# Normalization and gate of five sequences moved into attention's last sequence, expert weights split in its tail, last outputs split per head

## The chip, the cores and the metric

The kernel runs on one core of one Trainium2 chip. The metric is the device time of one execution in microseconds; three runs of the kernel before gave 1638.28, 1641.35 and 1638.28, median 1638.28. All times below are microseconds unless marked ns.

## The reference, cut to what matters

Two layers work on `h`, 8 sequences of 512 tokens with 128 features. Layer 0 (embedding, a long convolution, recurrent experts) is not touched. Layer 1 is attention and then a gated mixture of 8 experts, each on a layer norm of `h`:

```
h = h + attention(layernorm(h))        # 8 heads of 64, w_q, w_k, w_v, w_out, b_out
h = h + experts(layernorm(h)):
    p = softmax(relu(x @ gw1 + gb1) @ gw2 + gb2)        # 128 -> 64 -> 8
    w, idx = top_k(p, 2);  w = softmax(w)               # two experts for each token
    out = sum over e of combine[:, e] * (gelu(x @ we1[e] + be1[e]) @ we2[e] + be2[e])
```

All 8 experts are computed for all tokens; `combine` is zero for those not chosen. A product is taken from two f16 parts of each operand (high and low), as three matmuls: hence the many "split" steps, in which a high part is a cast and a low part is the value minus the high part.

## The kernel before, in words

`attention` is one block of instructions in which every engine runs its own queue and waits on semaphores. It goes through the sequences b = 0 to 7. A sequence has 32 steps (`STEPS_A`: 8 heads by 4 chunks of 128 keys). In a step PE multiplies the scores of step n + 2 (L1269, L1270) and the values of step n - 1 (L1340), ACT takes two exponentials of the scores (L1394, an f32 `prob`; L1395, its f16 high part) and POOL the low part, `prob` minus the high part (L1410). After every fourth step DVE finishes a head: `head_output`, a reciprocal (L1480) and a product (L1482). What else there is to do is spread over the 32 steps by hand, in the table that `background_tasks` writes: the projections, maxima and shifts of the sequence ahead (`AHEAD`: qk, v, max, shift), and of the sequence behind (`BEHIND`) the split of its outputs (`split` L1459, `split_low` L1462), their transposes (`turn` on PE L1315, `turned` on ACT L1386) and the output projection (`out`: PE L441, then DVE adds it to `model_h` L1467 and takes statistics L1470). Sequence 7 is the last: it has nothing ahead. Its own outputs have no sequence behind which they could go, and are split, turned and projected in a tail after its last step. PE's `values` of a head wait until DVE has finished the head two before (`o_ready`), ACT's exponentials until PE has taken the values four steps before (`av_done`).

`gated_experts` is the next block. It first loads its parameters and expert weights (SP, L1568 to L1572), turns the statistics of all 32 tiles of 128 tokens into a mean and a factor (DVE L1903 to L1913, a square root on ACT L1745), normalizes sequences 0 to 2 (`center` L1813, `high` on ACT L1703, `normalized_low` L1818), turns them on PE (L1604, taken by ACT L1707), runs their gate (hidden product, relu L1713, logits L1620, `score` L1829, then `shift`, `probabilities`, `take_best` twice, `share`: L1836 to L1875), and splits the weights of each expert (ACT L1696, L1697; DVE L1823, L1824). Then come 64 units, one for a sequence and an expert: `up` (PE, 6 matmuls of 512), `gelu` and a scaled copy (ACT L1736, L1741), `low` (DVE L1879), `down` (PE, 24 matmuls of 128) and `add` (DVE L1891). After the eighth expert of a sequence comes a bias product (L1660) and `add_bias` (L1899). Between units, at the places that `TURN_UNIT`, `SHIFT_UNIT`, `PICK_UNIT` and `SHARE_UNIT` give, PE, ACT and DVE turn and gate sequences 3 to 7, which POOL normalizes (L1798 to L1802), in two groups: 3, 4, 5 (12 tiles) and 6, 7 (8 tiles).

## Time and profile before

| | |
|---|---|
| median of three runs | 1638.28 |
| the profiled execution, its own time | 1637.13 |
| its span, first to last instruction | 1635.3 |
| attention, from its first matmul to the last statistics | 918.70 to 1400.04 |
| its sequence 7, head 7 of sequence 6 to its own head 7 on DVE | 1345.61 to 1387.15 |
| experts, from DVE's first instruction to the end | 1401.37 to 1635.3 |
| busy over the span | PE 85%, DVE 82%, ACT 64%, POOL 27% |

The chain of waits of the page says little of attention, as its cores of work are loops; the stretches have to be read from the busy times by window and from the timeline. In the timeline a row's first number is the start and the second how long it lasted (for "xN" the N together); what stands in brackets is idle time of the engine just before, and what ended it. Instructions of one engine overlap a little: the distance from one start to the next is what an instruction takes of its engine.

### The profile page before, as it was taken

What the parts mean: (1) busy time and instruction counts of PE and PEld (TensorE: products, weight loads), DVE (VectorE), ACT (ScalarE), POOL (GpSimd) and SP (SyncE); (2) the same over time, 40 slices, a digit from 0 to 9 for tenths busy, and PEclk for the clock granted to TensorE, in tenths of its full rate; (3) what the DMA queues carried; (4) which work ended last, traced back from release to release, by engine and by line L of the source; (5) the groups of instructions that cost most, each with busy time, mean ns of one, the idle gap of its engine ahead of it and who ended that gap; (6) DMA issues with size and microseconds to landing.
All of it is one profiled execution on the core that took longest, in us unless ns stands there. A gap on an engine that the chain in (4) does not pass through costs nothing. (4 is left out here: it accounts for less than half of the span.)

```text
span 1635.3 us, 29886 instructions
## 1 busy us (share of the span) xinstructions
PE 1385.6 (85%) x10956; PEld 767.7 (47%) x10956; DVE 1341.6 (82%) x2303; ACT 1038.6 (64%) x1370; POOL 436.1 (27%) x347
## 2 busy tenths in 40 slices
PE   0477357999999999999999488888988987598998
PEld 0332323444444444444444135555654654366766
DVE  8976769999999999998999667886786773587888
ACT  2120656666666565665666248888887988588886
POOL 7343200000000000000000337766675778230000
PEclk9989589999999999999999669999999999799999
DMA  3001221111011010110110221332033210100000
GB/s 93 16 0 40 81 47 41 30 33 29 25 26 22 25 26 21 26 26 20 26 26 2 69 54 46 70 79 60 22 78 79 48 32 2 54 8 8 14 15 14
DMA packets 64408, 58.61 MB, mean 36 GB/s; under 512 B 10321, under 2 KB 60305, under 8 KB 64273
## 3 DMA queue, kind: packets, MB, share of 16 engines
q1 hardware_dynamic: 63248, 54.64, 14.3%
q0 software_dynamic: 1024, 2.10, 0.5%
q8 instruction: 93, 1.52, 0.4%
q14 instruction: 43, 0.34, 0.1%
HBM read 29.25 MB, written 2.23 MB: 19 GB/s over the span
## 5 line engine op out<-in xcount | busy, mean ns | idle before, releaser
L841 PE MATMUL lstm_ps<-lstm_masked_x,routing_weight_parts 128*128 128x512 f16 x1488 | 362.1, 381 | 25.6 <-DVE lstm_masked_x L980 24.4
L914 ACT ACTIVATE lstm_gates<-lstm_ps,lstm_bias 128x1024 f32<-128x1024 f32 x248 | 272.6, 1108 | 161.7 <-PE lstm_ps L846 150.7
L1410 POOL TENSOR_TENSOR att_prob_parts<-att_prob,att_prob_parts 128x512 f16<-128x512 f32 x256 | 307.7, 1207 | 144.2 <-ACT att_prob_parts L1395 141.4
L846 PE MATMUL lstm_ps<-lstm_hidden_parts,routing_weight_parts 128*128 128x512 f16 x1344 | 326.6, 379 | 0.0
L1394 ACT ACTIVATE att_prob<-att_psS,att_prob_gain 128x512 f32<-128x512 f32 x256 | 189.1, 739 | 76.4 <-PE att_psS L1270 74.9
L841 PEld LDWEIGHTS lstm_ps<-lstm_masked_x,routing_weight_parts 128*128 128x128 f16 x1488 | 143.2, 98 | 194.1 <-DVE lstm_masked_x L980 27.8
L846 PEld LDWEIGHTS lstm_ps<-lstm_hidden_parts,routing_weight_parts 128*128 128x128 f16 x1344 | 131.5, 98 | 158.6
L1403 POOL MEMSET att_k_hi_ones<- 1x4096 f16 x2 | 7.0, 3504 | 738.4 <-POOLq L56 738.4
L1395 ACT ACTIVATE att_prob_parts<-att_psS,att_prob_gain 128x512 f16<-128x512 f32 x256 | 189.5, 740 | 0.0
L1447 DVE TENSOR_REDUCE att_max<-att_psM 128x1 f32<-128x512 f32 x256 | 162.9, 685 | 18.8 <-PE att_psM L1299 17.2
L1340 PEld LDWEIGHTS att_psV<-att_v_ones,att_prob_parts 128*128 128x128 f16 x3072 | 126.7, 99 | 87.8 <-POOL att_prob_parts L1410 40.4
L1340 PE MATMUL att_psV<-att_v_ones,att_prob_parts 128*128 128x65 f16 x3072 | 139.5, 196 | 10.8 <-POOL att_prob_parts L1410 10.0
L1299 PE MATMUL att_psM<-att_k_parts,att_q_twice 128*128 128x512 f16 x256 | 99.2, 420 | 32.5 <-DVE att_max L1447 21.7
L441 PE MATMUL ffn_psY<-ffn_w_parts,ffn_gelu_parts 128*128 128x128 f16 x1536 | 96.2, 219 | 10.1 <-DVE ffn_gelu_parts L1879 10.0
L441 PEld LDWEIGHTS ffn_psY<-ffn_w_parts,ffn_gelu_parts 128*128 128x128 f16 x1536 | 89.8, 98 | 28.9 <-DVE ffn_gelu_parts L1879 17.8
L1269 PE MATMUL att_psS<-att_q_twice,att_k_parts 128*128 128x512 f16 x256 | 100.1, 391 | 1.8 <-DMA att_q_lo_shift<-att_shiftT 1.3
L1270 PE MATMUL att_psS<-att_q_lo_shift,att_k_hi_ones 65*128 65x512 f16 x256 | 101.2, 395 | 0.0
L441 PE MATMUL ffn_psH<-model_xT,ffn_w_parts 128*128 128x512 f16 x384 | 94.7, 383 | 7.2 <-ACT ffn_gelu L1736 5.7
L925 ACT ACTIVATE lstm_hidden_parts<-lstm_hidden 128x1024 f16<-128x1024 f32 x64 | 67.6, 1056 | 51.6 <-DVE lstm_hidden L1000 51.6
L919 ACT ACTIVATE lstm_tanh_cell<-lstm_cell 128x1024 f32<-128x1024 f32 x64 | 67.7, 1057 | 50.7 <-DVE lstm_cell L993 38.1
L1005 DVE TENSOR_TENSOR lstm_hidden_parts<-lstm_hidden,lstm_hidden_parts 128x1024 f16<-128x1024 f32 x64 | 78.5, 1226 | 16.7 <-ACT lstm_hidden_parts L925 16.4
L1891 DVE SCALAR_TENSOR_TENSOR model_h<-ffn_psY,ffn_combine,model_h 128x128 f32<-128x128 f32 x256 | 72.0, 344 | 23.2 <-PE ffn_psY L441 23.2
(309 smaller groups left out, 2212.4 us busy)
## 6 DMA issues: line engine op xcount, KB each, us to landing
lstm_mask<-mask_rows SPq DMA_DIRECT2D x128, 128.0 KB, 3.9
att_q_twice<-att_qk SPq DMA_DIRECT2D x64, 128.0 KB, 2.4
att_k_parts<-att_qk SPq DMA_DIRECT2D x64, 128.0 KB, 2.4
att_q_lo_shift<-att_qk SPq DMA_DIRECT2D x32, 128.0 KB, 2.4
att_k_hi_ones<-att_qk SPq DMA_DIRECT2D x32, 128.0 KB, 2.4
scores_expert_weights<-in_Wi SPq DMA_DIRECT2D x8, 256.0 KB, 4.2
scores_expert_weights<-in_Wh SPq DMA_DIRECT2D x8, 256.0 KB, 4.1
ffn_w<-in_we SPq DMA_DIRECT2D x16, 128.0 KB, 2.4
```

Source lines behind the costliest of these rows:

```text
L441: last = pe.matmul(out, stationary(a), moving(b), start=start and n == 0, stop=stop and n == len(pairs) - 1, **options)
L841: last = T.matmul(ps[:, (n - 1) % BANKS, k, :], wp[:, e, a, g * D:(g + 1) * D], xm[:, u % 2, k, b, :], start=x == 0, stop=first and x == 2)
L846: last = T.matmul(ps[:, (n - 1) % BANKS, k, :], wp[:, e, a, GD + g * D:GD + (g + 1) * D], hp[:, e, k, b, :], start=False, stop=x == 2)
L914: A.activation(gates[:, g, :, :], ps[:, (n - 1) % BANKS, :, :], ACT.Tanh if g == CELL else ACT.Sigmoid, bias=bias[:, at:at + 1], scale=1.0 ...
L1269: T.matmul(psS[:, n % 3, :], KS[:, p, h, keys], QS[:, p, h, :], start=True, stop=False)
L1270: T.matmul(psS[:, n % 3, :], K2[0:HEAD + 1, p, h, keys], Q2[0:HEAD + 1, p, h, :], start=False, stop=True).then_inc(s_full, 1)
L1299: T.matmul(psM[:, j % 2, :], QS[:, p, h, c * P:(c + 1) * P], KS[:, p, h, :], start=True, stop=True).then_inc(max_full, 1)
L1340: last = T.matmul(psV[:, h % 2, i * (HEAD + 1):(i + 1) * (HEAD + 1)], pp[:, n % 4, a, i * P:(i + 1) * P], V1[:, p, v, c, h, :], start=(c = ...
L1394: A.activation(prob[:, n % 4, :], psS[:, n % 3, :], ACT.Exp, scale=HEAD ** -0.5, bias=gain[:, 0:1]).then_inc(p_full, 1)
L1395: A.activation(pp[:, n % 4, HI, :], psS[:, n % 3, :], ACT.Exp, scale=HEAD ** -0.5, bias=gain[:, 0:1]).then_inc(p_ready, 1)
L1410: nc.gpsimd.tensor_tensor(pp[:, n % 4, LO, :], prob[:, n % 4, :], pp[:, n % 4, HI, :], ALU.subtract).then_inc(p_lo, 1)
L1447: V.tensor_reduce(mx[:, j:j + 1], psM[:, j % 2, :], AX.X, ALU.max).then_inc(max_done, 1)
```

## The change

The memory of the gate and of the expert weights is set up before attention (class `Gate`; `qk` and `q_twice`, buffers of attention, are handed over to it: expert weights lie where `qk` was, gate scores where `q_twice` of even sequences was). Six small parameter loads go out at attention's start, and ACT splits the gate's first weight before its first projection. In sequence 7, a third kind of task (`GATING`) normalizes sequences 0 to 4 on DVE, turns them on PE and runs their gate as one group of 20 tiles. The expert weights are loaded by SP in sequence 7. DVE splits each head's output of sequence 7 right after the head, into the free `Q2`. In the tail ACT splits the weights of all experts high and DVE those of experts 0 to 3 low; transposes 1 and 3 go to another PSUM bank, from which DVE takes them. In `gated_experts` the units begin at once, statistics are taken for sequences 6 and 7 alone (its first two waits are those), and one group (5, 6, 7) is gated between units.

```diff
+GATE_GROUPS = ((0, 1, 2, 3, 4), (5, 6, 7))
+FIRST_NORM = (1, 5, 10, 14, 18)
 def background_tasks():
+    tasks[0].append(("moments", 0))
+    tasks[1].append(("rstd", 0))
+    for s in range(EARLY):
+        for kind, later in ("norm", 0), ("turn_norm", 3), ("take", 4), ("hidden", 5), ("relu", 6), ("logits", 8), ("score", 8):
+            tasks[FIRST_NORM[s] + later].append((kind, s))
+    for kind, at in ("scores_shift", 27), ("scores_exp", 27), ("first", 28), ("second", 29), ("gap_exp", 29), ("share", 31):
+        tasks[at].append((kind, 0))
...
-            sequence(SEQS - 1, 1, False, True)
+            sequence(SEQS - 1, 1, False, True, gating=True)
             step(SEQS, 0, 0)
-            for kinds, tiles in (("split", "split_low"), range(CHUNKS)), (("turn", "turned"), (0, 1)), (("out",), (0,)), (
-                    ("turn", "turned"), (2,)), (("out",), (1,)), (("turn", "turned"), (3,)), (("out",), (2, 3)):
+            for kind, j in (("expert", 0), ("expert", 1), ("expert", 2), ("turn", 0), ("turned", 0), ("turn", 1), ("turned", 1), ("out", 0), ("expert", 3), ("turn", 2),
+                            ("turned", 2), ("out", 1), ("turn", 3), ("turned", 3), ("out", 2), ("expert", 4), ("expert", 5), ("expert", 6), ("expert", 7), ("out", 3)):
...  SP
+            for to, name in ((gate.w1, "gw1"), (gate.b1, "gb1"), (gate.w2, "gw2"), (gate.b2, "gb2"), (gate.rank, "rank"), (gate.expert_b1, "be1")):
+                sp.dma_start(to[:, :], d[name]).then_inc(gate_in, 16)
...  ACT, ahead of its whole schedule
+            act.wait_ge(gate_in, 96)
+            A.activation(gate.w1_parts[:, HI, :], gate.w1[:, :], ACT.Copy, scale=W_SCALE_ROUTER).then_inc(gate_hi, 1)
...  ACT tasks
+                if kind == "moments":
+                    act.wait_ge(var_ready, 1)
+                    gate.deviation(A, KNOWN).then_inc(std_ready, 1)
...  DVE tasks
+                if kind == "norm":
+                    for c in range(CHUNKS):
+                        last = V.tensor_scalar(norm[:, j % 2, c, :], H[:, t, :], gate.mean[:, t:t + 1], gate.var[:, t:t + 1], ALU.subtract, ALU.mult)
+                    V.tensor_copy(norm_parts[:, j % 2, HI, :], flat).then_inc(norm_hi, 1)
+                    V.tensor_tensor(norm_parts[:, j % 2, LO, :], flat, norm_parts[:, j % 2, HI, :], ALU.subtract).then_inc(norm_lo, 1)
+                if kind == "take":
+                    V.tensor_copy(XT[:, j, :, :].rearrange("p a n -> p (a n)"), norm16).then_inc(xt_ready, 1)
...  DVE head_output
+                if is_last(b):
+                    V.tensor_copy(op_last[:, HI, :, here], O[:, p, :, here]).then_inc(last_hi, 1)
+                    V.tensor_tensor(op_last[:, LO, :, here], O[:, p, :, here], op_last[:, HI, :, here], ALU.subtract).then_inc(last_lo, 1)
...  gated_experts
-TURN_UNIT = {3: 3, 7: 4, 11: 5, 29: 6, 33: 7}
-SHIFT_UNIT, PICK_UNIT, SHARE_UNIT = {16: 1, 38: 2}, {18: 1, 40: 2}, {23: 1, 45: 2}
+TURN_UNIT = {5: 5, 9: 6, 13: 7}
+SHIFT_UNIT, PICK_UNIT, SHARE_UNIT, ROWS_UNIT = 19, 21, 26, (1, 28)
```

The first place at which instructions move is DVE's queue in sequence 7. Before, from its first head to the next there stand only heads and splits of sequence 6 (`att_o_parts`):

```order
L1480 RECIPROCAL att_reciprocal<-att_psV 128x4
L1482 TENSOR_TENSOR att_o<-att_psV,att_reciprocal 128x4x64
L1459 CAST att_o_parts<-att_o 128x512
L1462 TENSOR_TENSOR att_o_parts<-att_o,att_o_parts 128x512
L1459 CAST att_o_parts<-att_o 128x512
L1480 RECIPROCAL att_reciprocal<-att_psV 128x4
```

Of the changed kernel this is one round of the same queue, from head 2's end to head 3 (`att_k_parts` and `att_k_hi_ones` hold `norm` and its two parts, `att_q_lo_shift` the parts of the last outputs, `gate_q_twice` the scores):

```order
L1753 TENSOR_TENSOR att_o<-att_psV,att_reciprocal 128x4x64
L1760 CAST att_q_lo_shift<-att_o 128x4x64
L1762 TENSOR_TENSOR att_q_lo_shift<-att_o,att_q_lo_shift 128x4x64
L1726 COPY model_xT<-att_psM 128x1024
L1715 TENSOR_SCALAR att_k_parts<-model_h,gate_statistics 128x128 x4
L1721 CAST att_k_hi_ones<-att_k_parts 128x512
L1723 TENSOR_TENSOR att_k_hi_ones<-att_k_parts,att_k_hi_ones 128x512
L1751 RECIPROCAL att_reciprocal<-att_psV 128x4
```

Where DVE had two instructions for a head (and for four heads a few splits), it has two more for the head, seven for a normalization with its take, and a score.

The second place is PE's start of `gated_experts`. Before, transposes and the gate of sequences 0 to 2 stand around and between the first two `up`:

```order
L1604 MATMUL ffn_psT<-model_ident,ffn_norm_parts 128x128 x16
L441 MATMUL ffn_psG<-model_xT,ffn_gw_parts 64x512 x3
L1604 MATMUL ffn_psT<-model_ident,ffn_norm_parts 128x128 x8
L441 MATMUL ffn_psH<-model_xT,ffn_w_parts 128x512 x6
L1620 MATMUL ffn_psG<-ffn_gw,ffn_gate_hidden 128x8 x4
```

After the change the first three `up` and the first `down` follow one another (`gate_qk` is where the expert weights lie):

```order
L441 MATMUL ffn_psH<-model_xT,gate_qk 128x512 x18
L441 MATMUL ffn_psY<-gate_qk,ffn_gelu_parts 128x128 x24
L441 MATMUL ffn_psH<-model_xT,gate_qk 128x512 x6
L1853 MATMUL ffn_psT<-model_ident,gate_q_twice 128x128 x4
L441 MATMUL ffn_psY<-gate_qk,ffn_gelu_parts 128x128 x24
```

What was ahead of the first `up` is gone from this block and stands in sequence 7 of attention.

## Rows read from the trace of the kernel before

**Rows 1.** Busy time by window: us, busy (x instructions), PE clock, DMA.
```profile
1345.00:1387.00 42.00, 33.64 (x534) 20.36 (x530) 15.72 (x33) 39.40 (x65) 38.17 (x32) 1.00 0.01 2
1401.30:1436.50 35.20, 17.98 (x108) 10.20 (x108) 22.68 (x71) 24.39 (x42) 10.65 (x10) 0.76 0.23 62
```
**Rows 2.** Timeline of DVE and POOL in sequence 7.
```profile
1345.61 0.17 DVE L1480 RECIPROCAL att_reciprocal<-att_psV 128x4 f32<-128x4 f32 x1
...
1347.11 1.53 DVE L1462 TENSOR_TENSOR att_o_parts<-att_o,att_o_parts 128x512 f16<-128x512 f32 x1
1348.56 1.37 DVE L1459 CAST att_o_parts<-att_o 128x512 f16<-128x512 f32 x1
1345.64 5.31 POOL L1410 TENSOR_TENSOR att_prob_parts<-att_prob,att_prob_parts 128x512 f16<-128x512 f32 x4 [0.32 <-ACT att_prob_parts L1395]
1369.52 4.62 POOL L1410 TENSOR_TENSOR att_prob_parts<-att_prob,att_prob_parts 128x512 f16<-128x512 f32 x4 [0.92 <-ACT att_prob_parts L1395]
```
**Rows 3.** Timeline of DVE in the tail of attention, with POOL idle.
```profile
1387.15 0.17 DVE L1480 RECIPROCAL att_reciprocal<-att_psV 128x4 f32<-128x4 f32 x1
1387.81 0.43 DVE L1459 CAST att_o_parts<-att_o 128x512 f16<-128x512 f32 x1
1388.27 0.69 DVE L1462 TENSOR_TENSOR att_o_parts<-att_o,att_o_parts 128x512 f16<-128x512 f32 x1
1388.88 0.42 DVE L1459 CAST att_o_parts<-att_o 128x512 f16<-128x512 f32 x1
```
**Rows 4.** Layer 0's normalization (L482): durations in ns, min/median/max, first and last start, form.
```profile
L482 DVE TENSOR_SCALAR norm_norm<-model_h,norm_per_token x32: 332/336/1180, 163.6 to 177.5; 128x128 f32<-128x128 f32 x32
```
**Rows 5.** Timeline of the experts' first microseconds.
```profile
1402.48 1.28 ACT L1745 ACT_TABLE_LOAD   x1 [5.04 <-DVE ffn_statistics L1909]
1404.52 2.14 DVE L1813 TENSOR_SCALAR ffn_norm<-model_h,ffn_statistics 128x128 f32<-128x128 f32 x8
1415.85 1.19 DVE L1823 SCALAR_TENSOR_TENSOR ffn_w_parts<-ffn_w,ffn_w_parts 128x256 f16<-128x256 f32 x1
1442.01 1.17 PE L441 MATMUL ffn_psY<-ffn_w_parts,ffn_gelu_parts 128*128 128x128 f16 x18
```
**Rows 6.** Groups of DVE's instructions, experts' block: count | busy, mean ns | idle before.
```profile
L1852 DVE TENSOR_TENSOR ffn_first<-ffn_scores,ffn_per_token 128x96 f32<-128x96 f32 x2 | 0.5, 258 | 0.1
L1879 DVE SCALAR_TENSOR_TENSOR ffn_gelu_parts<-ffn_gelu,ffn_gelu_parts 128x1024 f16<-128x1024 f32 x64 | 78.3, 1223 | 9.8 <-ACT ffn_gelu_parts L1741 9.0
```
**Rows 7.** One 16-bit DVE instruction of layer 0, ns.
```profile
L1018 DVE TENSOR_TENSOR lstm_chosen<-lstm_masked_hidden x64: 683/685/692, 228.5 to 904.7; 128x1024 f16<-128x1024 f16 x64
```
**Rows 8.** Timeline of attention's start.
```profile
918.66 0.33 SPq L1235 DMA_DIRECT2D att_b_out<-in_b_out  x1
920.24 0.60 ACT L1381 ACTIVATE att_qk<-att_psM 128x512 f16<-128x512 f32 x1 [0.29 <-PE att_psM L441]
934.97 0.72 PE L1299 MATMUL att_psM<-att_k_parts,att_q_twice 128*128 128x512 f16 x2 [3.27 <-DMA att_k_hi_ones<-att_qk]
```
**Rows 9.** DMA issues: KB each, us from issue to landing.
```profile
ffn_b<-in_be SPq DMA_DIRECT2D x1, 8.0 KB, 1.8
```
**Rows 10.** The chain of waits between units: start, us, what.
```profile
1446.60 1.29 PE ffn_psH L441 x6
1447.89 1.34 PE ffn_psY L441 x24
1449.23 0.77 PE ffn_psG L441 x3
1456.29 0.99 PE ffn_psG L1620 x8
1457.27 0.55 PE ffn_psT L1604 x8
```
**Rows 11.** First and last `down` of the stretch in which group 6, 7 is gated.
```profile
1562.49 1.50 PE L441 MATMUL ffn_psY<-ffn_w_parts,ffn_gelu_parts 128*128 128x128 f16 x24
1585.53 1.51 PE L441 MATMUL ffn_psY<-ffn_w_parts,ffn_gelu_parts 128*128 128x128 f16 x24 [0.38 <-DVE ffn_gelu_parts L1879]
```

More of the change, by code:

```diff
@@ L1185, in attention, with sequence @@
         AHEAD, BEHIND = ("qk", "v", "max", "shift"), ("split", "split_low", "turn", "turned", "out")
+        GATING = ("moments", "rstd", "norm", "turn_norm", "take", "hidden", "relu", "logits", "score", "scores_shift", "scores_exp",
+                  "first", "second", "gap_exp", "share")
         def schedule(engine, task, step, tasks_first=False, lag=0):
-            def sequence(b, parity, ahead, behind):
+            def sequence(b, parity, ahead, behind, gating=False):
                 def run(n, chosen):
@@ L1304, in task @@
                     T.transpose(turned16[0:STEPS_A, 0:P], nm[:, :], ident16[:, :]).then_inc(shift_turned, 1)
-                if kind == "turn":
+                if kind == "turn" and is_last(b):
+                    pe.wait_ge(last_lo, HEADS)
+                    if j == 0:
+                        pe.wait_ge(out_done, b + 1)
+                    if j == 1:
+                        pe.wait_ge(scored, EARLY)
+                    if j == 2:
+                        pe.wait_ge(turn_done, b * CHUNKS + 1)
+                    if j == 3:
+                        pe.wait_ge(other_done, 1)
+                    to = other16 if j % 2 else turned16
+                    for part in range(PARTS):
+                        for i in range(CHUNKS):
+                            last = T.transpose(to[:, (part * CHUNKS + i) * P:(part * CHUNKS + i + 1) * P], op_last[:, part, j, i * P:(i + 1) * P], ident16[:, :])
+                    last.then_inc(turn_full, 1)
+                elif kind == "turn":
                     pe.wait_ge(o_lo, b * CHUNKS + j + 1)
@@ L1329, in task @@
                         last.then_inc(out_full, 1)
+                if kind == "turn_norm":
+                    pe.wait_ge(norm_lo, j + 1)
+                    if j == 0:
+                        pe.wait_ge(max_done, SEQS * STEPS_A)
+                    else:
+                        pe.wait_ge(xt_ready, j)
+                    for part in range(PARTS):
+                        for c in range(CHUNKS):
+                            last = T.transpose(norm16[:, (part * CHUNKS + c) * P:(part * CHUNKS + c + 1) * P],
+                                               norm_parts[:, j % 2, part, c * D:(c + 1) * D], ident16[:, :])
+                    last.then_inc(norm_turned, 1)
+                if kind == "hidden":
+                    pe.wait_ge(xt_ready, j + 1)
+                    if j == 0:
+                        pe.wait_ge(gate_parts, 1)
+                    else:
+                        pe.wait_ge(scored, j)
+                    split_products(T, psM[0:GATE_HIDDEN, 1, :], lambda part: gate.w1_parts[:, part, :], lambda part: XT[:, j, part, :],
+                                   True, True).then_inc(hidden_psum, 1)
+                if kind == "logits":
+                    pe.wait_ge(hidden_ready, j + 1)
+                    gate.logits(T, psM[:, 1, :], gate_hidden[:, j % 2, :]).then_inc(logits_psum, 1)
             def values(b, p, n):
@@ L1420, in _ @@
             pool.wait_ge(bias_added, 1)
-            pool.wait_ge(gain_ready, 2)
-            schedule(pool, task, step, lag=1)
+            schedule(pool, nothing, step, lag=1)
         @block.vector
@@ new lines, in task @@
+                if kind == "turned" and is_last(b) and j % 2:
+                    dve.wait_ge(turn_full, b * CHUNKS + j + 1)
+                    dve.wait_ge(out_full, b)
+                    V.tensor_copy(OT[:, j, :, :, :].rearrange("p a c q -> p (a c q)"), other16).then_inc(other_done, 1)
+                if kind == "expert" and j < 4:
+                    dve.wait_ge(experts_hi, j + 1)
+                    gate.expert_low(V, j).then_inc(experts_lo, 1)
+                if kind == "moments":
+                    dve.wait_ge(stats_ready, SEQS - 2)
+                    gate.moments(V, own, stats, KNOWN).then_inc(var_ready, 1)
+                    dve.wait_ge(gate_hi, 1)
+                    V.scalar_tensor_tensor(gate.w1_parts[:, LO, :], gate.w1[:, :], W_SCALE_ROUTER, gate.w1_parts[:, HI, :],
+                                           ALU.mult, ALU.subtract).then_inc(gate_parts, 1)
@@ L1473, in head_output @@
+                if kind == "first":
+                    dve.wait_ge(exped, 1)
+                    gate.probabilities(V, own, 0)
+                    gate.take_first(V, own, 0)
+                if kind == "second":
+                    gate.take_second(V, own, 0).then_inc(gap_ready, 1)
+                if kind == "share":
+                    dve.wait_ge(gap_exped, 1)
+                    gate.share(V, own, 0).then_inc(shared, 1)
             def head_output(b, p, h):
```

573 lines of the change are left out of this document (280 added, 293 removed).

## The prediction, made before the change was run

> **What bounds the kernel now.** I read the busy times by window first, to cut the part that the change touches into stretches, then the timeline of each stretch, then the chain of waits between units.
>
> Sequence 7 runs from DVE's head 7 of sequence 6 at 1345.61 to its own at 1387.15: 41.5 for 32 steps [rows 2, 3]. In it POOL is busy for 38.17 of 42.00, ACT for 39.40, PE for 33.64, DVE for 15.72 [rows 1]. DVE looks like the place for more work. But POOL goes back to back, and the two disturb one another: a cast of 512 takes DVE 0.43 in the tail, where POOL is idle, and 1.37 beside POOL; a subtraction of 512 takes 0.69 and 1.53 [rows 2, 3]. POOL's four instructions take 4.62 with DVE quiet and 5.31 with it busy [rows 2]. In layer 0, 128x128 `tensor_scalar`, which is what `norm` consists of, has a median of 336 ns and a longest of 1180 [rows 4]. So such a DVE instruction stands until POOL's present one is over, and POOL's next one starts before DVE's next.
>
> From 1401.3 to 1436.5 the experts' block prepares: PE is busy for 17.98 of 35.20 at clock 0.76 [rows 1]; `down` of unit 3 starts at 1442.01 [rows 5], 40.7 after the block's start. After that PE sets the pace: 1.29 for `up` and 1.34 for `down`, 2.63 for a unit, and what is gated between units comes on top [rows 10].
>
> **The change, part by part.**
>
> *Attention's start, +3.8.* ACT now waits for six loads. SP issues `b_out` at 918.66, and about 0.5 later each the others, the last near 921.8; a small load lands in 1.8 [rows 9], at about 923.7, and a small copy of 0.3 goes first. ACT's first projection moves from 920.24 to 924.0. Behind ACT stand DVE's low parts, PE's next projections (two banks) and SP's transfers; PE waits 3.27 for the latter before the first maxima at 934.97 [rows 8], so nothing takes the delay up: all of it counts. Bounds 2.5 and 5.
>
> *Sequence 7, +19.5.* First DVE's own work, as from one start to the next with POOL quiet:
> - a normalization: four `tensor_scalar` at 2.14/8 [rows 5], a cast 0.46, a subtraction 0.61 [rows 3], in all 2.2, five times: 11.0
> - a take, a 16-bit copy of 1024 out of PSUM. No such DVE row exists. Above, the f32 subtraction of 512, doubled, gives about 1.2 [rows 3]; below, the 16-bit instruction of 1024 has 0.685 [rows 7]. I take 0.7, the row of the same type and size; five times 3.5
> - heads: 0.66 each, eight of them, 5.3 [rows 3]; parts of seven heads, a cast and a subtraction of 256, half the length, about 0.7 each, 5.0
> - splits of sequence 6, four times 1.07 [rows 3]: 4.3; its addition and statistics 1.6
> - the gate of 20 tiles: 22 instructions. At 128x96 one has 258 ns [rows 6]; at 160 wide I take 0.36: 7.8 with the shorter ones; five scores 0.7
> - moments, weight and reciprocal 1.6.
>
> Together 40.8. In addition DVE's reciprocal waits for ACT's square root, which waits for the moments and needs a table load of 1.28 [rows 5]: 1.6. A cast costs DVE beside POOL some 0.9 more, as 1.37 against 0.43, and the subtraction 0.84 [rows 2, 3]. Two thirds of DVE's work (27.3 of 40.8: normalizations without the takes, splits, parts, gate) reads SBUF twice or is of the kinds seen to wait. POOL has 32 instructions; if two thirds of them meet such work, that is 32 × 0.9 × 0.67 = 19.3, of which I take 18.6, as some fall into the wait on ACT. DVE: 40.8 + 1.6 + 18.6 = 61.0, against 41.5: +19.5.
>
> Does a late DVE matter? Yes: PE stands for `norm_lo` at its transposes, for `xt_ready` at the hidden products, and for `o_ready` at a head's first values. Behind PE's wait stand the next scores, then ACT, then POOL. The other engines would be just below: PE gets five times a transpose (0.45), a hidden product (0.77) and logits (0.99) [rows 10], 11.0 on 33.64 busy, 44.7; ACT gets two table loads, a square root, five relu of 0.68, two small exponentials, 6.8 on 39.40, 46.2. So the last sequence can't stay under about 48, and it grows at least by 6.5 whatever DVE does.
>
> *The tail, -1.2.* Before, splits, transposes and projections take 14.2 from head 7 to the next block [rows 1, 3]. Three and a half of the four splits' 4.3 go ahead of the first transpose. But the first transpose waited only for the first of them, and the two tiles that DVE takes stand behind three experts' low parts (0.34 each, 2.0). PE's 32 transposes and 48 products stay, at the lower clock. I get 13.0. Bounds 0 and 3.
>
> *The experts' start, -22.7.* After the change PE begins with `up` at once; what is late next is ACT and DVE. ACT: moments until 1.0, table and root 2.8, gelu's table 4.1, unit 0 ready at 6.4, unit 1 at 8.7. DVE: moments 1.0, low parts of expert 4, which beside POOL's normalization take 1.19 an instruction [rows 5], 3.3; reciprocal and memset 4.2, expert 5 6.5, `low` of unit 0 (1.22 [rows 6], and a POOL instruction to wait for) 8.4, of unit 1 10.9, expert 6 12.6, `add` 13.7, `low` 14.9, expert 7 15.6, `add` 16.7, `low` 17.9. `down` of unit 3 then starts 18.0 after the block's start, not 40.7. Bounds 15.5 (POOL in nobody's way) and 21.
>
> *Between units, -9.5.* Three sequences are gated, not five: two times a hidden product 0.77, logits 0.99, transposes 0.55 [rows 10], 2.3, gives 4.6. The group of 8 tiles goes: from 1562.49 to 1585.53 seven units and a bias product (0.9) took 23.0, where 7 × 2.63 + 0.9 is 19.3 [rows 10, 11]: 3.7, and ACT's table loads to either side, about 1 more: I take 4.6. A set of row transposes, 0.3. The group of 12 tiles stays as it is.
>
> Moving the loads of expert weights into sequence 7 I cost at nothing: they lie on SP behind the last placements, 16 loads in 42. If that failed, ACT would wait for them in the tail.
>
> **Sum.** 3.8 + 19.5 - 1.2 - 22.7 - 9.5 = -10.1, on the profiled execution's 1637.13 (span 1635.3, and 1.8 around it): 1627.0. The median of the runs shown is 1638.28, 1.15 more, so I forecast 1628.
>
> At the take, a rule of the Trainium skill bears on the unseen price: "VectorE: DVE Perf Modes", section "Why PSUM operands drop a tier", has a PSUM operand allow two elements a cycle at most, where all operands are 16-bit, and one for f32. By it a take would be about 0.7, an estimate from that page, and the sum unchanged; by the doubled f32 row the five takes would cost 2.6 more, and the forecast be 1630.6.
>
> **The rivals.**
> *A: DVE's extra work hides.* If POOL's instructions mostly meet DVE's heads and takes, which read PSUM and show no such waiting (a head's reciprocal has 0.17 beside POOL and without it [rows 2, 3]), PE and ACT set the end of sequence 7 at about 50: +8.5 in place of +19.5, and 1617. For it: DVE and POOL alternate, and POOL pays only 0.15 to 0.4. Against: two thirds of DVE's list are of the kind that waits.
> *B: DVE and PE in lockstep, slower.* If every POOL instruction costs DVE the whole 0.9 (28.8) and DVE then stands at each of five takes for PE's transposes and a step in front of them (some 1.5 each, 7.5), sequence 7 takes 40.8 + 1.6 + 28.8 + 7.5 = 78.7, +37: 1646. The change is slower from +33 in sequence 7 on. The Trainium skill's page "SBUF — State Buffer", section "Who interferes with whom", speaks for this one: the shared pair of ports is an exclusive lock for whole instructions, taken by `tensor_scalar` and casts in a two-port mode and by two SBUF inputs, and the trace agrees that they wait (1180 ns against 336). Against: beside POOL nothing forces DVE to be at such an instruction each time.
> *C: the place is neutral.* Between main case and B, at 66 to 76 for sequence 7, the time is 1633 to 1643.
>
> **How the numbers follow.** The main case (sequence 7 at 56 to 66) gets 0.50, its own range 1623 to 1633; A 0.22; C 0.14, of it 0.10 within 0.2%, 0.04 faster; B 0.14. 0.2% is 3.3, about what a measurement of this kernel can tell from no change. Faster 0.50 + 0.22 + 0.04 = 0.76, same 0.10, slower 0.14. The range leaves out B, and A's lower end (0.05): 1615 to 1641.
>
> **What would show it.** In the changed kernel: ACT's first projection near 924.0; sequence 7 at 61 with DVE busy above 85% of it, `tensor_scalar` with longest above 1000 ns, and PE's waits there put down to DVE; takes near 0.7; the tail near 13; the first `down` 8.6 after the experts' first instruction, that of unit 3 at 18; one stretch, not two, with `down` further apart than 2.7. The prediction is wrong if PE or ACT, not DVE, ends the waits in sequence 7, if POOL's instructions there grow well beyond 1.3, or if the steady loop of sequences 1 to 6, whose instructions stay, runs otherwise.

## The result: 1634.6 us, faster by 3.7 where 10 was forecast

The changed kernel took 1634.61 us (median of 8, 1631.72 to 1635.80) against 1638.36 (median of 8) for the kernel before, measured beside it: ratio 0.9973, 95% interval 0.9962 to 0.9984. It is faster, by 3.75 us instead of the forecast 10.1. Spans of the two profiled executions: 1632.3 and 1635.3.

Busy time by stretch of the changed kernel; the stretches are sequence 7 (from the statistics of the addition of sequence 5 to the last head's reciprocal), the tail, the experts' block up to the `down` of unit 3, and the rest:

```profile
core 0: us, PE busy (x) PEld busy (x) DVE busy (x) ACT busy (x) POOL busy (x), PEclk, DMA share, GB/s
1350.23:1418.34 68.11, 52.38 (x630) 36.13 (x628) 54.69 (x119) 48.31 (x82) 38.92 (x32) 0.80 0.07 19
1418.34:1431.00 12.66, 7.46 (x80) 6.88 (x81) 7.01 (x20) 5.14 (x13) 0.04 (x1) 0.72 0.01 3
1431.00:1449.07 18.07, 14.20 (x113) 7.91 (x113) 17.56 (x29) 14.62 (x20) 14.67 (x11) 0.91 0.00 1
1449.07:1632.30 183.23, 173.55 (x1889) 123.28 (x1889) 151.83 (x343) 142.73 (x190) 3.06 (x2) 0.99 0.05 13
```

The same stretch of sequence 7 in the kernel before:

```profile
1344.83:1387.15 42.32, 33.81 (x535) 20.52 (x533) 16.05 (x33) 39.57 (x66) 38.34 (x32) 1.00 0.01 2
```

Stage by stage, from these rows and those of before:

| stage | before | after | difference | forecast |
|---|---|---|---|---|
| SP's first issue in attention | 918.66 | 919.99 | +1.3 | 0 |
| to ACT's first projection | 1.58 | 5.54 | +4.0 | +3.8 |
| sequences up to 7 | 424.6 | 424.7 | +0.1 | 0 |
| sequence 7 | 42.3 | 68.1 | **+25.8** | +19.5 |
| tail | 14.2 | 12.7 | -1.6 | -1.2 |
| to `down` of unit 3 | 40.7 | 18.1 | -22.6 | -22.7 |
| rest | 193.3 | 183.2 | -10.1 | -9.5 |

The +1.3 stands in code that the change leaves alone; over the profiles below that issue lies between 918.0 and 921.1, so it is scatter. Of the terms that were forecast one is far off, sequence 7. The attention's start, in the trace of after (start us, us; in brackets the idle time ahead and what ended it):

```profile
919.99 0.33 SPq L1386 DMA_DIRECT2D att_b_out<-in_b_out  x1
923.55 0.43 SPq L1407 DMA_DIRECT2D gate_expert_b<-in_be  x1
925.37 0.26 ACT L1617 ACTIVATE gate_w_parts<-gate_w 128x64 f16<-128x64 f32 x1 [4.09 <-DMA gate_expert_b<-in_be]
925.53 1.07 ACT L1583 ACTIVATE gate_qk<-att_psM 128x512 f16<-128x512 f32 x2
```

The sixth load, issued at 923.55, ends ACT's wait 1.8 later, as [rows 9] had it.

Now sequence 7. From the timeline of DVE, PE, ACT and POOL in it, rows left out:

```profile
1366.39 1.26 DVE L1762 TENSOR_TENSOR att_q_lo_shift<-att_o,att_q_lo_shift 128x256 f16<-128x256 f32 x1
1367.57 0.68 DVE L1680 TENSOR_TENSOR att_o_parts<-att_o,att_o_parts 128x512 f16<-128x512 f32 x1
1368.17 1.37 DVE L1677 CAST att_o_parts<-att_o 128x512 f16<-128x512 f32 x1
1369.58 0.69 DVE L1680 TENSOR_TENSOR att_o_parts<-att_o,att_o_parts 128x512 f16<-128x512 f32 x1
1370.19 1.38 DVE L1677 CAST att_o_parts<-att_o 128x512 f16<-128x512 f32 x1
1371.60 0.67 DVE L1726 COPY model_xT<-att_psM 128x1024 f16<-128x1024 f16 x1
1372.33 1.49 PE L441 MATMUL att_psM<-model_xT,gate_w_parts 128*64 128x512 f16 x3 [2.97 <-DVE model_xT L1726]
1373.75 0.61 PE L1429 MATMUL att_psS<-gate_q_twice,att_k_parts 128*128 128x512 f16 x1
1373.85 0.68 ACT L1192 ACTIVATE att_k_parts<-att_psM,gate_b 64x512 f32<-64x512 f32 x1 [3.86 <-PE att_psM L441]
...
1379.71 0.19 DVE L1196 TENSOR_TENSOR gate_q_twice<-att_psM,gate_b 128x32 f32<-128x32 f32 x1 [3.29 <-PE att_psM L1188]
1386.77 0.62 PE L1518 MATMUL att_psM<-model_ident,att_k_hi_ones 128*128 128x128 f16 x8 [1.87 <-DVE att_k_hi_ones L1723]
```

DVE works without a gap, its casts at 1.37 beside POOL, and comes late to the take. PE's hidden product stands 2.97 for it, with the next scores queued behind. ACT stands 3.86 at its relu, with exponentials behind that. Then PE is late, and DVE stands 3.29 at the next score, with the next normalization queued behind it; so PE later stands 1.87 at those transposes. What one engine loses is handed to the other as a wait. The clock takes part too: the products at 1373.75 ran at half speed, and the last section shows since when. In sequence 7 (engine, tile and line waited for: us in total, times, longest):

```profile
DVE gate_q_twice L1196 <- PE att_psM L1188: 5.4, 3, 3.3
DVE att_reciprocal L1751 <- PE att_psV L1542: 5.1, 2, 2.6
ACT gate_per_token L1235 <- DVE gate_per_token L1231: 4.6, 1, 4.6
PE att_psM L441 <- DVE model_xT L1726: 3.0, 1, 3.0
DVE gate_statistics L1706 <- ACT gate_statistics L1176: 0.2, 1, 0.2
```

DVE is idle for 11.3 in all (the rest is 0.4 for an exponential of the gate and 0.2 at a take), busy for 54.7, and 2.1 goes between instructions.

### The profile page after: what moved, and what is told of

Read it like the earlier page. It is cut to its first block and busy times, and to the rows that moved or that the text cites. A ratio compares the mean times of both kernels' runs of the same rounds, so it can differ in the third digit from the quotient of the medians.

```text
span 1632.3 us, 29857 instructions
## 1 busy us (share of the span) xinstructions
PE 1390.7 (85%) x10956; PEld 775.0 (47%) x10956; DVE 1366.2 (84%) x2314; ACT 1022.6 (63%) x1353; POOL 429.1 (26%) x340
## 5 line engine op out<-in xcount | busy, mean ns | idle before, releaser
L1613 ACT ACTIVATE att_prob<-att_psS,att_prob_gain 128x512 f32<-128x512 f32 x256 | 185.4, 724 | 83.2 <-PE att_psS L1430 81.8
L1614 ACT ACTIVATE att_prob_parts<-att_psS,att_prob_gain 128x512 f16<-128x512 f32 x256 | 185.7, 725 | 0.0
L1542 PEld LDWEIGHTS att_psV<-att_v_ones,att_prob_parts 128*128 128x128 f16 x3072 | 131.6, 101 | 83.3 <-POOL att_prob_parts L1631 28.4
L1459 PE MATMUL att_psM<-att_k_parts,gate_q_twice 128*128 128x512 f16 x256 | 99.5, 421 | 32.4 <-DVE att_max L1665 22.1
L1429 PE MATMUL att_psS<-gate_q_twice,att_k_parts 128*128 128x512 f16 x256 | 102.4, 400 | 4.8 <-ACT att_prob_parts L1614 3.5
L441 PE MATMUL ffn_psY<-gate_qk,ffn_gelu_parts 128*128 128x128 f16 x1536 | 96.1, 219 | 8.3 <-DVE ffn_gelu_parts L1989 7.2
L441 PEld LDWEIGHTS ffn_psY<-gate_qk,ffn_gelu_parts 128*128 128x128 f16 x1536 | 90.3, 98 | 24.9 <-DVE ffn_gelu_parts L1989 11.1
L441 PE MATMUL ffn_psH<-model_xT,gate_qk 128*128 128x512 f16 x384 | 94.5, 383 | 4.3 <-PEq L56 3.3
L2001 DVE SCALAR_TENSOR_TENSOR model_h<-ffn_psY,gate_q_twice,model_h 128x128 f32<-128x128 f32 x256 | 71.9, 343 | 20.8 <-PE ffn_psY L441 20.8
```

What stands on the lines that cost most here:

```text
L441: last = pe.matmul(out, stationary(a), moving(b), start=start and n == 0, stop=stop and n == len(pairs) - 1, **options)
L1429: T.matmul(psS[:, n % 3, :], KS[:, p, h, keys], QS[:, p, h, :], start=True, stop=False)
L1459: T.matmul(psM[:, j % 2, :], QS[:, p, h, c * P:(c + 1) * P], KS[:, p, h, :], start=True, stop=True).then_inc(max_full, 1)
L1542: last = T.matmul(psV[:, h % 2, i * (HEAD + 1):(i + 1) * (HEAD + 1)], pp[:, n % 4, a, i * P:(i + 1) * P], V1[:, p, v, c, h, :], start=(c = ...
L1613: A.activation(prob[:, n % 4, :], psS[:, n % 3, :], ACT.Exp, scale=HEAD ** -0.5, bias=gain[:, 0:1]).then_inc(p_full, 1)
L1614: A.activation(pp[:, n % 4, HI, :], psS[:, n % 3, :], ACT.Exp, scale=HEAD ** -0.5, bias=gain[:, 0:1]).then_inc(p_ready, 1)
```

## The experiments

Two theories. **Throughput**: DVE's list, with its waits beside POOL, is as long as the stage, and what is taken from the list is won. **Lockstep**: DVE, PE and ACT wait for one another in turn, and the stage is longer than any list. Every run starts from the changed kernel. Two of them leave part of its computation out, and are there to measure only: e7 (most of the low parts of sequence 7) and e9 (the gate of the first 20 tiles has no meaning in it). Each is timed against the kernel before on its own chip.

| run | edit | us, median | ratio to before (95%) | seq. 7 | DVE busy | PE clock |
|---|---|---|---|---|---|---|
| changed | | 1634.61 | 0.9973 (0.9962-0.9984) | 68.1 | 54.7 | 0.80 |
| e12 | the same again | 1633.77 | 0.9963 (0.9950-0.9977) | 68.2 | 54.7 | 0.80 |
| e1 | gate's input moved | 1629.79 | 0.9955 (0.9942-0.9968) | 68.3 | 54.7 | 0.80 |
| e2 | gap and share in tail | 1631.85 | 0.9958 (0.9940-0.9975) | 61.5 | 55.9 | 0.91 |
| e3 | steps further apart | 1631.83 | 0.9960 (0.9946-0.9974) | 65.5 | 57.1 | 0.88 |
| e4 | no split per head | 1629.47 | 0.9950 (0.9937-0.9963) | 61.8 | 47.9 | 0.89 |
| e5 | e1+e2+e4 | 1624.12 | 0.9906 (0.9891-0.9921) | 60.1 | 46.3 | 0.87 |
| e6 | e1+e2+e3 | 1628.36 | 0.9931 (0.9918-0.9945) | 64.1 | 55.4 | 0.87 |
| e7 | POOL at a quarter | 1618.13 | 0.9871 (0.9856-0.9886) | 52.4 | 40.9 | 0.95 |
| e8 | e1+e2, takes on ACT | 1623.94 | 0.9909 (0.9896-0.9923) | 62.4 | 49.2 | 0.90 |
| e9 | e1, PE unchained | 1624.41 | 0.9915 (0.9902-0.9929) | 63.4 | 56.5 | 0.85 |
| e10 | e5, takes on ACT | 1624.35 | 0.9918 (0.9904-0.9931) | 59.8 | 40.9 | 0.87 |
| e11 | e10, second pick in tail | 1624.79 | 0.9916 (0.9903-0.9930) | 56.7 | 38.0 | 0.88 |

The three columns on the right are of sequence 7 in the one profiled execution of each; a clock of 1.00 is 2.4 GHz. In total time the intervals of e1, e2, e3 and e4 overlap that of the changed kernel and that of its repeat, e12, so what one such edit is worth has to be read from the stages. Those of e5 to e11 lie clear of both.

**e1: the attention's start.** Removed ahead of ACT's schedule and put into sequence 7's first task:

```diff
                 if kind == "moments":
+                    act.wait_ge(gate_in, 96)
+                    A.activation(gate.w1_parts[:, HI, :], gate.w1[:, :], ACT.Copy, scale=W_SCALE_ROUTER).then_inc(gate_hi, 1)
```

> ScalarE's wait for the small inputs of the gate and its copy of w1 move from the start of attention (where the projection's first activation started 5.5 us after the queue's first issue, against 1.6 before) into sequence 7, ahead of the moments of the normalization. All theories of sequence 7 say the same of it: the projection's first activation comes back to 1.5 to 2 us after the first issue, the time falls by 3.5 to 4.1 us, and sequence 7 changes by less than 1 us. If the DMAs of the weights bound the start of attention in any case, the fall is under 1 us.

ACT's first projection starts 1.58 after SP's first issue again, sequence 7 keeps its 68.3. Taken against the changed kernel by the two ratios this is worth 0.18%, 2.9 us; by the medians 4.8. The profile's 4.0 lies between. The term stands by the profile; the intervals of the two ratios overlap.

**e2: the gaps' exponential out of the queue.**

```diff
-    for kind, at in ("scores_shift", 27), ("scores_exp", 27), ("first", 28), ("second", 29), ("gap_exp", 29), ("share", 31):
+    for kind, at in ("scores_shift", 27), ("scores_exp", 27), ("first", 28), ("second", 29):
...  tail
+("gap_exp", 0), ahead of ("out", 0); ("share", 0) behind ("out", 2)
```

> The exponential of the gaps and the share of the winner move from steps 29 and 31 of sequence 7 to the tail, behind the exponentials. Theory 1, lockstep (each engine's queue stands for a result that another engine makes, with work ready behind it): ScalarE no longer stands 4.6 us with the exponentials of steps 30 and 31 behind it, sequence 7 gets 3 to 4.6 us shorter, the tail 0.5 to 2 us longer, the total falls by 1.5 to 4 us. Theory 2, throughput (VectorE's own instructions and their waits beside GpSimd set the stage): sequence 7 changes by less than 1 us, since no VectorE instruction is taken away, and the total stays within 1 us or rises by the tail's part.

The profiled execution has sequence 7 at 61.5 with no DVE work removed, and the tail with the experts' start no longer (30.9 against 30.7). But 6.6 is not what the edit is worth. The seven executions took 1626.7 to 1627.2 (three) and 1631.9 to 1634.0 (four), and the profiled one was of the short ones. The trace says where the 6.6 went. Sequence 7 in three pieces, up to the first reduction of the gate's 20 tiles (L1201), through its two picks (up to L1231), and to the end; the changed kernel first, then e2:

```profile
1350.23:1404.83 54.60, 44.81 (x505) 30.20 (x504) 42.41 (x86) 40.99 (x66) 33.02 (x27) 0.78 0.08 24
1404.83:1412.60 7.77, 5.88 (x106) 4.56 (x101) 6.85 (x16) 2.96 (x6) 3.59 (x3) 1.00 0.01 2
1412.60:1418.34 5.74, 1.69 (x24) 1.36 (x24) 5.43 (x17) 4.35 (x11) 2.31 (x2) 0.73 0.00 0
```

```profile
1349.70:1399.14 49.44, 40.75 (x505) 28.50 (x504) 44.92 (x86) 40.41 (x66) 33.18 (x27) 0.90 0.08 24
1399.14:1408.24 9.10, 6.95 (x130) 5.41 (x126) 8.18 (x17) 7.11 (x16) 5.98 (x5) 1.00 0.01 2
1408.24:1411.18 2.94, 0.00 (x0) 0.00 (x0) 2.80 (x10) 0.00 (x0) 0.00 (x0) 0.85 0.00 0
```

In the first piece the two kernels have the same instructions, and still it took 54.60 in one and 49.44 in the other: 5.2 of the 6.6 came ahead of the edit. The edit is worth the rest, 1.5: ACT's stand of 4.6 at step 29 is gone, but as ACT and POOL now go on beside the picks, these take DVE 1.3 longer. e5 against e4, where the first pieces are alike (48.8 and 48.8), has 1.7 for the same edit. The first piece also shows that the same queues can run in two ways. In e2's execution DVE never stood at a score, and PE's clock was 0.90 instead of 0.78. Three profiles of the unedited first piece, those of the changed kernel, e1 and e12, agree within 0.2.

**e3 and e6: more distance between the steps.**

```diff
-FIRST_NORM = (1, 5, 10, 14, 18)
+FIRST_NORM = (1, 4, 8, 12, 16)
-        for kind, later in ("norm", 0), ("turn_norm", 3), ("take", 4), ("hidden", 5), ("relu", 6), ("logits", 8), ("score", 8):
+        for kind, later in ("norm", 0), ("turn_norm", 4), ("take", 5), ("hidden", 7), ("relu", 8), ("logits", 10), ("score", 10):
```

> Steps of the normalization and gate are put further apart (normalization of a sequence to its turn 4 steps instead of 3, take to hidden 2 instead of 1, relu to logits 2), the first normalizations come a little earlier, no instruction is added or removed. Theory 1, lockstep: the waits of TensorE for the take (3.6 us) and for the normalization (3.2 us), and of VectorE for the scores (5.4 us), shrink to under a third, TensorE's clock in sequence 7 rises from 0.80 to over 0.9, sequence 7 falls from 68 to 60 to 64 us and the total by 4 to 8 us. Theory 2, throughput of VectorE beside GpSimd: the waits only change their place, sequence 7 and the total change by less than 1.5 us.

> Gate's input moved, the exponential of the gaps and the share in the tail, and the steps of the gating further apart; no instruction less on VectorE. VectorE is idle for 3.4 us of 61.5 in sequence 7 once the exponential of the gaps is out of it. Theory 2: nothing is left to gain from order, sequence 7 stays within 1.5 us of 61.5, the whole is 4 us under the run with the exponential alone, by the start. Theory 1: the order still matters, sequence 7 falls to 57 to 59.

Both theories miss. DVE's idle time fell to 6.2 and 6.8 and the clock rose to 0.88 and 0.87, in the direction of lockstep but short of its 0.9, and sequence 7 gained only 2.6 in e3; e6, at 64.1, fits neither the 57 to 59 of lockstep nor the 61.5 of throughput. (That 61.5 was e2's short execution, so e6 doesn't show that distance did harm; e1 with e2 alone wasn't run.) The timeline of DVE and PE in e3 shows why:

```profile
1360.46 4.52 DVE L1715 TENSOR_SCALAR att_k_parts<-model_h,gate_statistics 128x128 f32<-128x128 f32 x4
1365.02 1.27 DVE L1721 CAST att_k_hi_ones<-att_k_parts 128x512 f16<-128x512 f32 x1
1366.32 1.52 DVE L1723 TENSOR_TENSOR att_k_hi_ones<-att_k_parts,att_k_hi_ones 128x512 f16<-128x512 f32 x1
...
1370.04 0.69 DVE L1726 COPY model_xT<-att_psM 128x1024 f16<-128x1024 f16 x1
1370.78 1.49 PE L441 MATMUL att_psM<-model_xT,gate_w_parts 128*64 128x512 f16 x3 [6.40 <-DVE model_xT L1726]
```

PE's wait for the second take, 2.97 in the changed kernel, has become 6.40: the third normalization (step 8 now, where it was 10) stands ahead of that take (step 9) in DVE's queue and takes 7.3 beside POOL. Here the added distance didn't help, as the engine that is waited for had other work ahead of it.

**e4: the splits for each head undone.**

```diff
-                if is_last(b):
+                if is_last(b) and h == HEADS - 1:
...  all of op_last in one place, tile by tile
+                    for j in range(CHUNKS):
+                        V.tensor_copy(op_last[:, HI, j, :], O[:, p, j, :]).then_inc(last_hi, 1)
```

> The splitting of the last outputs for each head is taken out and done in the tail for each tile, as before the change; 14 instructions of VectorE fewer in sequence 7, about 5 us of its time there at the durations of the profile (some 0.3 to 0.4 us each). Theory 2, throughput of VectorE: sequence 7 is shorter by 4 to 5 us, the tail longer by 2 to 4, the total falls by 1 to 2 us. Theory 1, lockstep: VectorE has idle time in which the splitting goes, so sequence 7 changes by less than 2 us, the tail gets 2 to 4 us longer and the total rises by 1 to 3 us.

Sequence 7 is 6.4 shorter, with 6.8 less of DVE busy; tail and experts' start together are 2.4 longer (33.1 against 30.7). By the profile this part of the change costs more than it brings. But 5.8 of the 6.4 lie in the first piece (48.8 against 54.6), which e2's execution ran in 49.4 with all the splits in place, so the price of the splits isn't pinned down; the ratio is 0.9950 against 0.9973, with intervals that just touch. Throughput comes nearer than lockstep, and is exceeded. But DVE's idle time did not shrink, it was 12.3: the shorter list left the stage longer than the list by as much as before.

**e7: how much of DVE's time is waiting beside POOL.** POOL takes 128 of 512 elements in sequence 7; the low parts of the other three quarters of the probabilities are not computed.

```diff
+                wide = SEQ // 4 if is_last(b) else SEQ
-... tensor_tensor(pp[:, n % 4, LO, :], prob[:, n % 4, :], pp[:, n % 4, HI, :], ALU.subtract)
+... tensor_tensor(pp[:, n % 4, LO, :wide], prob[:, n % 4, :wide], pp[:, n % 4, HI, :wide], ALU.subtract)
```

> In the last sequence GpSimd's subtraction takes 128 of 512 elements (the low parts of the other probabilities are left as they were, so that part of the computation is left out). Its instruction should take about 0.4 us instead of 1.24. No work of VectorE is taken away. If VectorE's longer instructions are waits for GpSimd's present one, its subtraction of 256 elements falls from 785 ns to under 500, its tensor_scalar from 518 to under 350, and its busy and issue time in sequence 7 from 56.8 to 42 to 46 us, which checks the 40.8 us of own work; sequence 7 falls to 50 to 58, as what is idle now stays or not. If the lengthening comes from elsewhere, the durations stay.

DVE's groups in sequence 7 (busy us, mean ns of one), of the changed kernel and then of e7:

```profile
L1715 DVE TENSOR_SCALAR att_k_parts<-model_h,gate_statistics 128x128 f32<-128x128 f32 x20 | 9.1, 518 | 0.0
L1762 DVE TENSOR_TENSOR att_q_lo_shift<-att_o,att_q_lo_shift 128x256 f16<-128x256 f32 x7 | 5.5, 785 | 0.2
L1677 DVE CAST att_o_parts<-att_o 128x512 f16<-128x512 f32 x4 | 5.0, 1257 | 0.0
L1726 DVE COPY model_xT<-att_psM 128x1024 f16<-128x1024 f16 x5 | 3.4, 681 | 0.2 <-PE att_psM L1518 0.2
```

```profile
L1716 DVE TENSOR_SCALAR att_k_parts<-model_h,gate_statistics 128x128 f32<-128x128 f32 x20 | 6.1, 367 | 0.0
L1763 DVE TENSOR_TENSOR att_q_lo_shift<-att_o,att_q_lo_shift 128x256 f16<-128x256 f32 x7 | 3.0, 426 | 0.2
L1678 DVE CAST att_o_parts<-att_o 128x512 f16<-128x512 f32 x4 | 1.9, 479 | 0.0
L1727 DVE COPY model_xT<-att_psM 128x1024 f16<-128x1024 f16 x5 | 3.4, 684 | 1.5 <-PE att_psM L1518 1.5
```

Nothing of DVE's own work has changed, yet the cast falls from 1257 to 479 and the subtraction from 785 to 426, while the take out of PSUM stays at 0.68. The Trainium skill's page "SBUF — State Buffer", section "Who interferes with whom", names the kinds that share ports with GpSimd; by that list the casts and the subtractions with two SBUF inputs wait and the take need not, and the trace agrees. The row of sequence 7 in e7:

```profile
1350.55:1402.92 52.37, 44.29 (x630) 32.26 (x628) 40.90 (x119) 47.00 (x82) 14.98 (x31) 0.95 0.09 27
```

DVE's busy time is 40.9 against 54.7: the waiting beside POOL is 13.8, at least (POOL's instruction still took 483 ns). The expectation had the `tensor_scalar` under 350 ns; it came to 367. PE also gets the low parts sooner here, so the 15.7 us of sequence 7 are not DVE's alone.

**e9: the same work with two waits of PE gone.** PE's transposes read attention weights instead of the normalization, and its hidden products the turned input of the last sequence, so neither has to wait for DVE; the gate of the first 20 tiles is left without meaning.

```diff
                 if kind == "turn_norm":
-                    pe.wait_ge(norm_lo, j + 1)
...  T.transpose(...)
-                                               norm_parts[:, j % 2, part, c * D:(c + 1) * D], ident16[:, :])
+                                               wp[:, part, c * D:(c + 1) * D], ident16[:, :])
                 if kind == "hidden":
-                    pe.wait_ge(xt_ready, j + 1)
...
-                    ... lambda part: XT[:, j, part, :],
+                    ... lambda part: XT[:, SEQS - 1, part, :],
```

> On the kernel with gate's input moved: TensorE's transposes of the gating read weights and no longer stand for VectorE's normalization, and its hidden products read the turned input of the last sequence and no longer stand for VectorE's take. All instructions stay, so the gate of the first 20 tiles is left meaningless. Theory 1, the stage is longer than any engine's list because VectorE and TensorE wait for one another in turn: the stalls of 3.0 and 2.9 us at the take and the normalization go, VectorE's idle time falls from 11.3 to under 6, sequence 7 falls from 68.3 to 59 to 64 us, the whole from 1629.8 to 1621 to 1626. Theory 2, VectorE's list with its waits beside GpSimd sets the length whatever TensorE waits for: sequence 7 stays at 66 or more and the whole within 1.5 us.

```profile
1344.58:1407.98 63.40, 48.34 (x630) 34.06 (x628) 56.48 (x120) 47.91 (x82) 39.18 (x32) 0.85 0.07 20
```

Its waits in the same stretch:

```profile
PE att_psM L441 <- DVE gate_q_twice L1196: 5.3, 3, 4.4
ACT gate_per_token L1235 <- DVE gate_per_token L1231: 4.6, 1, 4.6
DVE att_reciprocal L1749 <- PE att_psV L1540: 2.0, 1, 2.0
DVE gate_q_twice L1196 <- PE att_psM L1188: 2.0, 1, 2.0
```

DVE is busy for 56.5, a little more than in e1 (54.7), and idle for 4.8 instead of e1's 11.5; sequence 7 is 4.9 shorter and the median 5.4 lower than e1's. Throughput said at least 66. As e2 shows, one profile could differ by as much without an edit, so the times have to bear it: the five executions of e9 (1621.7 to 1625.6) all lie below the six of e1 (1629.3 to 1631.7), and the intervals of the ratios are apart. So waits of PE for DVE do lengthen the stage, with no work taken from DVE. How much of the 4.9 went by way of the clock (0.80 in e1, 0.85 here) isn't shown. It isn't all gone either: the second hidden product now stands 4.4 for DVE's score, which must have read the bank before.

**e5, e8, e10, e11: how far it goes.** e8 and e10 move the takes:

```diff
...  ACT tasks; the same task is gone from DVE
+                if kind == "take":
+                    act.wait_ge(norm_turned, j + 1)
+                    A.activation(XT[:, j, :, :].rearrange("p a n -> p (a n)"), norm16, ACT.Copy).then_inc(xt_ready, 1)
```

e11 in addition moves `("second", 0)` from step 29 to the tail, ahead of `("gap_exp", 0)`.

> Three edits together: gate's input at the start of attention moved, the exponential of the gaps and the share in the tail, the splits for each head taken out. Alone they were worth -4.0 at the start, -6.6 in sequence 7, and -6.4 in sequence 7 with +2.4 in the tail. If the last two work on different things (a wait of VectorE that the exponentials of steps 30 and 31 caused, and VectorE's own work), sequence 7 falls from 68.1 to 54 to 56 us and the whole by 13 to 15 us against the changed kernel, to about 1620. If they take the same slack, sequence 7 stays at 59 to 61 and the whole falls by 8 to 9, to about 1625. With VectorE idle for only 3.4 us after the first of them and 7.3 us of work taken out by the second, theory 2 (VectorE's throughput) expects the first.

> Gate's input moved, the exponential of the gaps and the share in the tail, and the five takes done by ScalarE instead of VectorE (0.68 us each there, about 1.0 on ScalarE at the row of 1024 16-bit elements). Theory 2: VectorE's list is 3.4 us shorter, sequence 7 falls from 61.5 by 2 to 3.5 us. Theory 1: ScalarE now stands for TensorE's transposes with the exponentials behind it, sequence 7 stays or grows by up to 4 us.

> Gate's input moved, the exponential of the gaps and the share in the tail, the splits for each head taken out, takes on ScalarE. Medians against the run of before: the first three together -15.0, the first two with the takes -15.1, the first alone -8.0. If each microsecond taken from VectorE still counts, the takes add another 4 to 5: about -19.5, 1619. If ScalarE and TensorE set the pace by then (ScalarE is busy for 47.9 of 60.1 and gets 5 more), it stays within 1.5 us of -15.

> As the run before it in this list, with the second of the gate's two picks (7 instructions of VectorE, 2.5 us with GpSimd idle) moved from step 29 of sequence 7 to the tail as well. With the three edits together ScalarE's last exponentials ended 5.8 us before VectorE came to the last head's reciprocal, behind these instructions. If VectorE is what is late there, sequence 7 falls by 2 to 3 us and the tail grows by less than 1.5, where VectorE waits for TensorE anyway: 1 to 2 us faster than the run before it. If the tail is as full as the sequence, no difference.

The rows of sequence 7 of e5 and of e10:

```profile
1347.81:1407.89 60.08, 47.60 (x630) 33.44 (x628) 46.25 (x98) 47.88 (x81) 38.50 (x32) 0.87 0.07 20
```

```profile
1345.96:1405.78 59.82, 48.20 (x630) 33.19 (x628) 40.90 (x94) 51.76 (x86) 38.30 (x32) 0.87 0.08 23
```

In sequence 7 e5 came out as its second expectation, 60.1, where throughput had expected 54 to 56: 8.0 less than the changed kernel, with 2.6 more behind it. e8 comes to the same time by another way. Its sequence 7, 62.4, lies where lockstep had it, but against e2's short execution; what the takes alone are worth isn't known. e10 takes 5.4 more from DVE than e5 and gains nothing (1624.35 against 1624.12): by now DVE's list is not what sets the length. ACT got the takes, and is busy for 51.8 instead of 47.9, so this run can't say what does. DVE is then idle for 17.5 of 59.8, most of it at scores and reciprocals that PE is to deliver. e11 shortens sequence 7 by 3.1 and lengthens tail and experts' start by 3.1 (36.1 against 33.0), where less than 1.5 was expected: what leaves the sequence comes back in the tail. e5, e8 and e10 are alike within their intervals and beat both kernels; e5 is 0.94% faster than before (0.79 to 1.09), against 0.27% for the change.

**e12: the changed kernel again.**

> The changed kernel as it is, again, on the chip of these runs: how much its stages move from one profile to another. The run with only the exponential of the gaps moved took 1626.7 to 1634.0 in seven executions, in two groups, so sequence 7 may fall into more than one pattern. If it does here too, sequence 7 is 62 us in some profiles and 68 in others, and the time lies between 1628 and 1636; if not, it is 68 again and the time 1634 to 1636.

The profile repeats itself, 68.2 with the same busy times, so the 68.1 is not a single odd execution. One execution in five took 1628.4, the others 1632.4 to 1634.5. No profile of such a short one of this kernel was taken; e2's first piece is the nearest there is, the same instructions in 5.2 less at a higher clock. What decides between the two stays open.

## Why the prediction was partly wrong

**Right, with their sizes:** the attention's start (+4.0 for +3.8, and e1 took it back), the tail (-1.6 for -1.2), the experts' start (-22.6 for -22.7), the units after it (-10.1 for -9.5). The `down` of unit 3 came at 18.1 for 18.0, the first one at 7.8 for 8.6, so there errors cancelled. The -9.5 rests on a misreading: the bias product that it counts between 1562.49 and 1585.53 stands outside, at 1560.28 and 1586.88, so gating 8 tiles took 4.6 there and not 3.7, and the term should have been -10.4, still near the measured one. The take's price was right, 0.68 for 0.7. The direction was right; the time, 1634.6 for 1628, fell within the range, in case C, not in the main one.

**Wrong: sequence 7, +25.8 for +19.5.** The step that failed is the one that made DVE's list the length of the stage: 40.8 of own work, 18.6 of waiting beside POOL, and 1.6 of waiting for ACT, 61.0 in all. Measured were 68.1, from a start 0.8 earlier. Its terms against the profiles:

- own work 40.8: in e7, with POOL's instructions cut from 1243 to 483 ns, 40.9 busy and 2.2 between instructions. Right to about 2
- beside POOL 18.6: at least 13.8. The argument "two thirds of 32, 0.9 each" was too dear by up to a third (the two thirds were 28.1 of 40.8 by its own list, not 27.3, which would have made it dearer still)
- waiting for ACT's root 1.6: 0.2. But DVE's idle time is 11.3, of it 5.4 at the scores and 5.1 at reciprocals. **What this is above the 1.6, 9.7 us, is the term that the sum lacked**

It was partly luck that the sum missed by 7.1 and no more, as the waits beside POOL, too dear, made up for some of the missing term. The profile showed the prediction's own sign of being wrong, too: PE ended DVE's waits. And DVE was busy for 80% of the stage, not for above 85%.

A second thing was put at nothing, the clock. The prediction had PE at 44.7 busy, from rows at 1.00; it was 52.4 at 0.80, and 44.3 at 0.95 in e7. e2's first piece shows that it goes with the length: the same instructions took 5.2 less at 0.90 than at 0.78, and DVE's stands at the scores were gone.

The prediction knew the waits of PE for DVE and named them. It used them only to argue that a late DVE matters, and forecast no time in which DVE itself stands. With in-order queues on both sides each late result holds back the other side's next one. Rival B did say that DVE stands (five takes, 7.5 us), but paired it with the largest port waits and so put it at 1646; the runs show standing of that size with less than the main case's port waits, and not at the takes (0.2) but at scores and reciprocals. e9 ties the idle time to the waits: with two of them gone it is 6.7 less than in e1, with DVE's work unchanged. That a shorter list also helps (e4, e5) fits both: DVE is then less late.

What could have been read ahead: each gated sequence is handed over six times (normalization to transposes, to the take, to the hidden product, to the relu, to the logits, to the score) within 8 steps of some 1.3 us, on queues that also carry the scores and exponentials, with DVE planned at over 85%. Such a stretch has little slack to give a late result.

**Open:** what sets the last 57 to 60 us, with ACT busy for 51.8 and PE for 48.2 in e10; and how the lower clock divides between cause and effect. PE's busy time is 4.8 us higher in the changed kernel (52.4) than in e5 (47.6) with the same instructions of PE. A lower clock makes PE late, and a late PE makes DVE and then PE stand; no run holds one of the two fixed.

## What to carry to other kernels

When work is put into a loop whose engines already feed one another, don't price it by the longest list alone: walk the handovers, and for each ask what stands behind the wait in both in-order queues. A wait for a result that isn't needed yet (the gaps' exponential ahead of two steps' exponentials, six loads ahead of the first projection) is best moved to where nothing is queued behind it: neither of these moves made the tail and the experts' start longer by more than 0.2, and they were worth 4.0 us and some 1.5. More distance between steps need not pay: look first at what the delivering engine has queued at that place. And before an edit is priced by one profile, compare the stretch ahead of the edit, which has to be the same.

## What the runs showed of the hardware

In sequence 7 of the changed kernel PE's clock went to and fro between its two levels, 1.00 (2.4 GHz) and 0.50 (1.2 GHz). Two stretches and two products, at either level:

```profile
1365.60:1366.60 1.00, 1.00 (x19) 0.71 (x16) 0.93 (x3) 0.39 (x2) 1.00 (x2) 1.00 0.00 0
1367.66:1369.30 1.64, 1.64 (x15) 0.98 (x14) 1.64 (x2) 0.57 (x1) 1.52 (x1) 0.50 0.00 0
```

```profile
1365.70 0.38 PE L1429 MATMUL att_psS<-gate_q_twice,att_k_parts 128*128 128x512 f16 x1
1367.66 0.61 PE L1429 MATMUL att_psS<-gate_q_twice,att_k_parts 128*128 128x512 f16 x1
```

A product of 512 took 0.38 at 1365.70 and 0.61 at 1367.66. The fall came before PE's stand of 2.97 (1369.35 to 1372.33), so that stand didn't cause it; ahead of it PE had stood for 1.02, up to 1365.25. The clock was still at 0.50 after the stand, up to 1377.6. So slow products and stands lie side by side here, and this trace alone can't say which costs what. Over sequence 7 the granted clock was 0.80, against 0.95 in e7 and 1.00 in the kernel before, and the same 630 matmuls were busy for 52.4 us against 44.3 in e7.
